# Attention block on eight cores: one PSUM bank per tile for the closing chain, value spreading and one norm on GpSimd, reordered engine programs

## The diff under test

All steps of a tile's closing chain use that tile's own bank (`CHAIN_BANK`), except the gate projection (`GATE_BANK`). ScalarE copies the values of two tiles in one instruction to `v_raw`, and GpSimd multiplies them by the mask into their diagonals (`spread`), in place of four ScalarE copies each. GpSimd also splits the queries of tile 1 by head (`heads`) in one instruction, in place of four on ScalarE, and norms tile 1 (`norm1(1)`), which VectorE did. The load of `qkv_sb` is issued by SyncE once the first tile of x has arrived, where ScalarE issued it at the start. The call orders of all four engine programs change. The diff is cut to its core; in the parts left out the bank names are replaced, and the rest of the ScalarE and VectorE programs is reordered in the way that TensorE's below shows.

```diff
+NORM1_POOL = 1
...
+        v_raw = sb("v_raw", [P, 2, 2 * P])
...
-        ATTN_BANK = (X, X, S0, S2)
-        WO_BANK = (Y, Y, S1, S3)
-        N2_BANK = (X, X, S0, S2)
-        UP_BANK = (Y, Y, S1, S3)
-        GATE_BANK = (X, X, S0, S2)
-        DOWN_BANK = (Y, Y, S1, S3)
-        X2T_BANK = (X, X, S0, S2)
-        SPEC2_BANK = (Y, Y, S1, S3)
+        CHAIN_BANK = (Y, TURN_BANK, S0, S2)
+        GATE_BANK = (X, X, S1, S3)
...
+            sp.wait_ge(x_in[0], 16)
+            sp.dma_start(qkv_sb[:], qkv).then_inc(qkv_in, 16)
...
+            def heads(k):
+
+                pool.wait_ge(roped_pool[0], k)
+                lo, hi = UNITS[k]
+                shape = [P, TJ * (hi - lo), 4, BQ]
+                src = rope[:, 0, cols(k)].rearrange("p (j n) -> p j n", n=BQ)
+                g.tensor_tensor(q_heads[:, TJ * lo:TJ * hi], src.unsqueeze(2).to_broadcast(shape),
+                                qmask.unsqueeze(1).unsqueeze(3).to_broadcast(shape), ALU.mult).then_inc(heads_pool, 1)
+
+            def spread(n):
+
+                pool.wait_ge(v_out, n + 1)
+                shape = [P, 2 * TJ * QUADS, 4, HD]
+                dst = v_heads[:, 2 * TJ * n:2 * TJ * (n + 1)].rearrange("p j i (c e) -> p (j i) c e", c=4)[:, :, :, 0:HD]
+                src = v_raw[:, n].rearrange("p (a d) -> p a d", d=HD)
+                g.tensor_tensor(dst, src.unsqueeze(2).to_broadcast(shape),
+                                vmask.unsqueeze(1).unsqueeze(3).to_broadcast(shape), ALU.mult).then_inc(vbd_ready, 1)
...
             ones_columns()
             power(1)
+            power(2)
+            norm1(1)
             residual_input(0)
-            power(2)
             residual_input(1)
             norm1(2)
-            residual_input(2)
             rope_both()
-            residual_input(3)
+            heads(1)
+            spread(0)
             rope_one(0)
             rope_one(1)
+            residual_input(2)
+            residual_input(3)
+            spread(1)
             residual_sum(0)
             norm2(0)
-            gate(0)
-            power_2(0)
             residual_sum(1)
             norm2(1)
+            gate(0)
             residual_sum(2)
             residual_sum(3)
             gate(1)
+            power_2(0)
...
-            act.dma_start(qkv_sb[:], qkv).then_inc(qkv_in, 16)
...
-            def spread_values(n, c):
+            def values_out(n):
                 act.wait_ge(v_mm, (2, 3)[n])
-                src = V_BANK[n][:, 0:2 * P].rearrange("p (a d) -> p a d", d=HD)
-                dst = v_heads[:, 2 * TJ * n:2 * TJ * (n + 1)].rearrange("p j i (c e) -> p (j i) c e", c=4)
-                activation(dst[:, :, c, 0:HD], src, ACT.Copy, scale=vmask[:, c:c + 1]).then_inc(vbd_ready, 1)
+                activation(v_raw[:, n], V_BANK[n][:, 0:2 * P], ACT.Copy).then_inc(v_out, 1)
...
             turned_x(0)
+            turned_x(1)
             centred_x()
             sines()
-            turned_x(1)
             act.preload_act_table_set("natural_log_exp_and_others")
             act.wait_ge(consts_dve, 5)
+            x_ln(0)
             square()
-            x_ln(0)
-            x_ln(1)
             x_exp(0)
+            turned_x(2)
             mag_ln(0)
             centred_weights()
             mag_exp(0)
-            turned_x(2)
+            x_ln(1)
+            x_exp(1)
             x_ln(2)
-            x_exp(1)
             square(1)
-            x_exp(2)
...
             exp(0, 0)
-            spread_values(0, 0)
+            values_out(0)
             exp(0, 1)
             normedT(2)
             exp(0, 2)
             exp(0, 3)
-            split_heads(1, 0)
-            split_heads(1, 1)
-            split_heads(1, 2)
-            split_heads(1, 3)
-            spread_values(0, 1)
-            spread_values(0, 2)
-            spread_values(0, 3)
             split_heads(2, 0)
             split_heads(2, 1)
+            values_out(1)
             split_heads(2, 2)
-            split_heads(2, 3)
-            o_copy(0)
             exp(1, 0)
             exp(1, 1)
             exp(1, 2)
             exp(1, 3)
-            spread_values(1, 0)
-            spread_values(1, 1)
-            spread_values(1, 2)
-            spread_values(1, 3)
-            attn_T(0)
+            split_heads(2, 3)
+            o_copy(0)
             exp(2, 0)
...
-            norm1(1)
...
-                pe.wait_ge(*((yn_dve, k + 1) if k < 2 else (yn_pool, 1)))
+                pe.wait_ge(*((yn_dve, k + 1) if k < NORM1_POOL else (yn_pool, k + 1 - NORM1_POOL)))
...
-                    pe.wait_ge(heads_act, 7)
+                    pe.wait_ge(heads_pool, 1)
                 if g == 2:
                     pe.wait_ge(roped_pool[1], 1)
-                    pe.wait_ge(heads_act, 11)
+                    pe.wait_ge(heads_act, 7)
...
                 pe.wait_ge(o_out, t + 1)
-                if t > 0:
-                    pe.wait_ge(attn_done, t)
+                if t == 0:
+                    pe.wait_ge(vbd_ready, 2)
+                    pe.wait_ge(rot_out[0], 2)
+                    pe.wait_ge(rot_out[1], 2)
+                if t == 1:
+                    pe.wait_ge(rot_out[1], 3)
+                if t == 2:
+                    pe.wait_ge(exp_done, QUADS * (NG - 1) + 1)
+                if t == 3:
+                    pe.wait_ge(exp_done, QUADS * (NG - 1) + 3)
...
             def attn_T(t):
                 pe.wait_ge(attn_done, t + 1)
+                transposes(CHAIN_BANK[t], attn, t, t + 1, attnT_mm)
+
+            def project_out(t):
+                pe.wait_ge(attnT_out, t + 1)
                 if t == 0:
-                    pe.wait_ge(rot_out[1], 3)
...
             keep_warm(5, OUT_BANK)
             turned_x(0)
             keep_warm(2, S3)
-            centred_x()
             turned_x(1)
             keep_warm(2, S3)
+            centred_x()
+            turned_x(2)
             spectral_first()
             keep_warm(1, S3)
             centred_weights()
             keep_warm(2, S3)
-            turned_x(2)
             spectral(1)
             spectral(2)
             mask(0, 0)
...
             score(3)
-            normed2T(0)
-            weigh(4)
-            hidden(0)
+            weigh(5)
             shift(3, 0)
+            attn_T(0)
+            weighedT(1)
             shift(3, 1)
+            mask(4, 0)
             shift(3, 2)
             shift(3, 3)
-            mask(4, 0)
-            weigh(5)
             mask(4, 1)
+            attn_T(1)
             mask(4, 2)
-            hidden_gate(0)
+            project_out(0)
             mask(4, 3)
             score(4)
             weigh(6)
-            project_down(0)
             shift(4, 0)
+            weigh(7)
             shift(4, 1)
             shift(4, 2)
-            turned_x2(0)
-            weigh(7)
-            spectral_2(0)
+            weighedT(2)
+            normed2T(0)
             shift(4, 3)
-            weighedT(1)
+            project_out(1)
             weigh(8)
-            attn_T(1)
-            weighedT(2)
+            hidden(0)
             weigh(9)
-            project_out(1)
+            hidden_gate(0)
             attn_T(2)
             weighedT(3)
+            normed2T(1)
             project_out(2)
             attn_T(3)
-            normed2T(1)
+            hidden(1)
             project_out(3)
-            hidden(1)
+            project_down(0)
+            hidden_gate(1)
             normed2T(2)
-            hidden_gate(1)
+            turned_x2(0)
             hidden(2)
             normed2T(3)
             hidden_gate(2)
             hidden(3)
+            spectral_2(0)
             project_down(1)
             hidden_gate(3)
             turned_x2(1)
             project_down(2)
             spectral_2(1)
+            project_down(3)
             turned_x2(2)
-            project_down(3)
+            turned_x2(3)
             spectral_2(2)
-            turned_x2(3)
             spectral_2(3)
```

## The computation

```python
def spectral(x):                       # theta, phi and their noise: 128 x 128
    real = x @ cos(theta + theta_noise)
    imag = x @ sin(phi + phi_noise)
    return sqrt(real * real + imag * imag)

x = x + 0.5 * spectral(layernorm(x))   # x: (8, 512, 128)
y = layernorm(x)
h = y + attention(layernorm(y) * g1 + b1)          # 16 heads of 8, rotary, causal, window of 128
z = layernorm(h) * g2 + b2
x = x + h + (silu(z @ w1) * (z @ w3)) @ w2         # hidden width 352
x = x + 0.5 * spectral(layernorm(x))
```

## Baseline

| | us |
|---|---|
| median of 3 runs | 69.38 |
| lowest to highest | 68.79 to 69.40 |
| the profiled execution | 69.92 |
| its span, slowest core | 68.0 |
| TensorE busy | 58.2 (85%) |
| VectorE busy | 49.0 (72%) |
| ScalarE busy | 46.7 (69%) |
| GpSimd busy | 17.9 (26%) |

### Profiler output for the unedited kernel

How to read it: one execution, slowest core, us unless ns; L and a number is a source line. 1 busy time by engine, 2 the same in 40 slices (tenths; PEclk the granted TensorE clock), 3 DMA queues, 4 the chain that set the end, 5 groups by cost and what they waited for, 6 DMA issues and landing times.

```text
span 68.0 us, 1878 instructions; the slowest of 8 cores (66.0 to 68.0 us)
## 1 busy us (share of the span) xinstructions
PE 58.2 (85%) x729; PEld 43.5 (64%) x729; DVE 49.0 (72%) x132; ACT 46.7 (69%) x136; POOL 17.9 (26%) x38
## 2 busy tenths in 40 slices
PE   0869979798999999999999999999975999999400
PEld 0316537274876787886789788899743999866100
DVE  1219514489899998999999997999496356784540
ACT  0702999969489999966720991499347498998850
POOL 5601602631698440000340005002046105002000
PEclk9999999999999999999999999999999559999995
DMA  0784089100000000000000000000100000000111
GB/s 0 148 220 155 2 275 338 78 0 0 10 10 0 0 10 0 0 10 0 0 0 0 10 0 0 0 0 10 39 0 0 0 0 0 0 10 0 39 39 39
DMA packets 1720, 2.45 MB, mean 36 GB/s; under 512 B 176, under 2 KB 1200, under 8 KB 1712
## 3 DMA queue, kind: packets, MB, share of 16 engines
q1 hardware_dynamic: 1424, 1.70, 8.0%
q10 hardware_dynamic: 288, 0.63, 3.7%
HBM read 2.07 MB, written 0.26 MB: 34 GB/s over the span
## 4 chain that ended last, share of the span: by engine, by line
PE 56%; ACT 16%; DVE 14%; DMA 6%; issue 3%; POOL 1%; DVEq 0%
PE ps L1015 12%; PE ps L1056 6%; PE ps L981 6%; DMA xt<-x 6%; PE ps L992 6%; PE ps L928 5%; ACT mag L336 4%; PE ps L1061 4%; PE ps L1067 4%; PE ps L883 3%; DVE prob_T L717 3%; ACT ln_var L336 3%; DVE nmax L707 2%; PE ps L960 2%; PE ps L1025 2%
## 5 line engine op out<-in xcount | busy, mean ns | idle before, releaser
L336 ACT ACTIVATE prob<-ps 128x480 f32<-128x480 f32 (+1 forms) x20 | 10.5, 578 | 5.8 <-PE ps L992 5.8
L707 DVE TENSOR_REDUCE nmax<-ps 128x3 fp32r<-128x480 f32 (+1 forms) x20 | 12.0, 654 | 0.8 <-PE ps L981 0.6
L717 DVE STREAM_TRANSPOSE prob_T<-prob 128x480 f32<-128x480 f32 (+1 forms) x20 | 12.3, 657 | 0.2
L1015 PE MATMUL ps<-prob_T,v_heads 128*36 128x96 f32 (+3 forms) x256 | 9.7, 227 | 0.1
L1015 PEld LDWEIGHTS ps<-prob_T,v_heads 128*36 128x36 f32 x256 | 8.8, 113 | 1.2 <-issue 0.5
L878 PE MATMUL ps<-ident_b 128*128 128x512 bf16 x17 | 6.7, 513 | 1.9 <-POOL ident_b L244 1.9
L992 PE MATMUL ps<-nmax,ident_r 128*128 128x480 f32 (+1 forms) x20 | 7.4, 432 | 0.1
L336 ACT ACTIVATE ln_var<-mv,const_col 128x1 f32<-128x1 f32 (+1 forms) x17 | 4.6, 289 | 2.4 <-DVE mv L632 2.3
L981 PE MATMUL ps<-rope,q_heads 32*128 32x160 f32 (+4 forms) x128 | 5.6, 304 | 0.0
L981 PEld LDWEIGHTS ps<-rope,q_heads 32*128 32x128 f32 x128 | 4.4, 185 | 0.9 <-ACT q_heads L336 0.3
L1056 PE MATMUL ps<-n2T,late_sb 128*128 128x128 f32 x24 | 4.6, 342 | 0.3 <-ACT n2T L336 0.3
(11 more groups left out here) (100 smaller groups left out, 115.5 us busy)
## 6 DMA issues: line engine op xcount, KB each, us to landing
late_sb<-late SPq DMA_DIRECT2D x1, 640.0 KB, 5.9
cos_sin<-tables SPq DMA_DIRECT2D x1, 512.0 KB, 4.7
qkv_sb<-qkv ACTq DMA_DIRECT2D x1, 358.0 KB, 5.3
raw<-angles ACTq DMA_DIRECT2D x1, 256.0 KB, 4.3
out<-x SPq DMA_DIRECT2D x4, 64.0 KB, 1.5
xt<-x SPq DMA_DIRECT2D x2, 64.0 KB, 4.3
xt<-x SPq DMA_DIRECT2D x1, 128.0 KB, 5.2
```

The lines of the kernel that those rows point to most:

```text
L336: return nc.scalar.activation(*a, **k)
L707: v.tensor_reduce(nmax[:, g, i, 0:n], SCORE_BANK[i][:, 0:n * cs].rearrange("p (j c) -> p j c", c=cs), AX, ALU.max, negate=True).then_inc(m ...
L717: v.transpose(dst, src).then_inc(turned, 1)
L1015: ins = mm(dst, v_heads[:, j, 2 * a + b, :], turned_blocks(2 * a + b, col, high - low), start=(j == first), stop=True, skip_group_check=True)
```

## A guess before measuring

The prediction took TensorE to bound the attention loop and the order of hand-offs between four engines the tail. It summed 2.0 + 0.4 - 0.9 = 1.5 us saved and forecast 67.8 us, range 66.2 to 69.6.

## Measured

The kernel needs nearly the same time, 0.39% less.

| | before | changed |
|---|---|---|
| median of 22 runs each | 69.39 us | 69.03 us |
| lowest of them | 68.79 us | 68.96 us |
| ratio, 95% interval | | 0.9961 [0.9946, 0.9976] |
| spans of the eight cores, profiled run | 66.0 to 68.0 us | 66.2 to 67.0 us |

The change saves 0.3 to 0.4 us of 69, where 1.6 us was forecast; the time lies inside the range given, 66.2 to 69.6 us. Ratios are of fast runs alone: in some executions, whatever the kernel, the cores of a die show a lower clock and the time is some per cent longer, as in one of the 22 before (74.57 us).

What follows compares the result with a forecast made beforehand.

Steps and rivals of the forecast that it cites:

- 2.4 us had been counted: First scores to end of weighing: 2.0 us from the loop's end plus 0.4 us from work given to GpSimd.
- 2.0 us would come off its end: Attention loop, TensorE full: with tile 0's steps moved out, the weighing was to end 2.0 us earlier.
- the 2.8 us out and 0.4 us in: TensorE in the loop: tile 0's down-projection, gate, spectral matmuls and second transpose leave (2.8); tile 1's output projection enters (0.4).
- 0.4 us from ScalarE's work given to GpSimd: Group 1's head split becomes one GpSimd multiply, eight value spreads two copies: 0.4 us gained before the first weighing.
- 0.2 us for tile 1's norm on GpSimd: Tile 1's normalisation on GpSimd: 0.80 instead of 0.34 us, 0.2 us of it lost on the path.
- 0.7 us for the sine: Head: centring after second transpose and two warm-up matmuls, sine after the centring copy; 0.7 us lost.
- A tail that loses half a microsecond to ScalarE's extra work and regains it from the clock: Tail after the last weighing: half a microsecond lost to added ScalarE work, as much regained from a higher clock.
- 2.3 had been counted: ScalarE in the tail: about 3.5 us more from tile 0's gating and spectral part, less 1.2 already done for tile 1.
- The 1.5 us of the sum: Whole kernel: 2.0 + 0.4 - 0.9 = 1.5 us saved, the 0.9 being sine delay and tile 1's norm.

## Review

### Why the prediction was wrong

The main cause: between the first scores and the end of the weighing the changed kernel gains only 0.3 us, where 2.4 us had been counted. The tail gains another 0.2 us and no longer has cores at half the clock, and the reordered head gives 0.82 us back. With the centring matmul and its copy alone put back ahead of the second transpose the changed kernel took 68.21 us, against 69.03. The kernel before with only six warm-up matmuls added in its tail took 68.78, against 69.4 to 69.5, so that the clock is worth 0.6 to 0.7 us by the medians (the interval of that ratio allows 0.6 to 1.3). From the first scores to the last addition cores with full clock took 48.29 us, against 48.82, 0.53 less. By the medians these three come to what was measured: 0.53 + 0.6 or 0.7 - 0.82 is 0.3 or 0.4 us.

The difference of the two kernels just named, 0.57 us, is near those 0.53, but that proves less than it seems. In the kernel with the early load of the weights pack and the busy tail, the first scores began at 15.49 to 16.15 us over the eight cores; in the one with the late load, at 15.24 to 15.62. That steadier head, and the 0.2 us that the changed kernel spends outside its longest span, pull in opposite directions, and no run separates them. No run takes the new banks apart from the new order either, so that what gave the tail its 0.2 us stays open.

- **The attention loop was taken to be limited by TensorE, full at 5.41 us of 5.50, so that 2.0 us would come off its end with tile 0's gate, down projection and spectral part: the step that failed.** The loop as a whole, from the first scores to the end of the weighing, went from 32.39 to 32.09 us. Three errors lie in it. First, "full" was read from the busy time of matmuls, 5.41 us of 5.50; the weight loads filled only 4.15 of those 5.50 us. The Trainium skill warns of it in "Perfetto Trace Analysis", section "Identifying the Most-Contended Engine": the busy share of matmuls is no good measure of how near TensorE is to its limit, because pipelined instructions look smaller in the trace, and the share of the weight loads is one of the two to use instead. The trace agrees: by matmuls the loop before was 99% full (32.14 of 32.39 us), by loads 81% (26.27), and by loads it is 77% full now. Second, less left than the 2.8 us out and 0.4 us in that were counted: from the third scores on, loads fell from 16.98 to 15.72 us, by 1.26 and not 2.4. The four steps of tile 0 that left hold about 1.9 us of loads, and besides tile 1's projection tile 0's turn moved in, 0.4 us that had not been counted. Third, only about half of what left came back: the stretch shrank by 0.67 us (20.31 to 19.64). With 1.94 us of further loads left out of the weighing it shrank by another 0.97; with 2.1 us less work for VectorE by only 0.15, so that VectorE's maxima are not what held it.
- **Where the other half goes.** TensorE's program is in order, and its waits grew. From the third scores to the end of the weighing, the time in which it loaded no weights went from 3.33 to 3.92 us. From the second scores on it waited 1.4 us for exponentials ahead of the masks (0.4 before) and 0.7 us for the output copies (0.2 before). The weighings were also spread unevenly: three stood between the third and fourth scores, a stretch that took 0.77 us longer than before, and one between the fourth and fifth, 1.05 us shorter; before, it was two and two. With two and two again in the changed kernel, the two stretches together took 11.09 us instead of 11.51, but the last one 0.26 us more, and the kernel took 69.05 us, against 69.03. What sets the length of the lightly loaded stretches stays open.
- **0.4 us from ScalarE's work given to GpSimd: wrong sign.** The first two groups took 0.37 us longer. GpSimd had the heads of tile 1 split at 21.59 us (1.04 us) and the first values spread at 23.44 (1.89 us), ahead of the first weighing at 25.23. So the 0.34 us that TensorE had waited for ScalarE's head split ahead of the second scores is gone. But TensorE's own order took its place: both projections of tiles 2 and 3 stand ahead of these scores in both kernels, and the changed one also calls the first mask of the second group ahead of the second shift. That mask waits for the first exponential, and the shift, the next exponential and the copy of the normed input come later by it: the projections start 4.87 us behind the first scores instead of 4.73, which is 0.14 of the 0.18 us that this group lost. That is read from the traces; no run tested it.
- **0.2 us for tile 1's norm on GpSimd: not seen.** From the sine to the first scores the kernel before takes 9.6 us on six cores and up to 10.0 on the others, the changed one 9.4 us on six and 9.6 on two.
- **0.7 us for the sine, delayed by the centring matmul that now follows the second transpose and two warm-up matmuls: right,** 0.82 measured, by the way that was named: the angles were ready at 5.68 us, and ScalarE stood idle 0.86 us for that matmul.
- **A tail that loses half a microsecond to ScalarE's extra work and regains it from the clock: the gain right in kind, the loss not seen.** On cores with full clock the tail went from 16.43 to 16.20 us, although ScalarE's work in it rose from 13.13 to 14.38, by 1.25 us where 2.3 had been counted. The clock is worth more than half a microsecond: the two cores whose clock fell had tails of 17.25 and 17.29 us. From 49 to 52 us TensorE is now busy 2.78 us of 3.00 on every core, instead of 1.68 on most, and the clock reads 1.00 on all. Since the slowest of eight cores is timed, two such cores are enough.

In the sum: 2.0 us counted for the end of the loop and 0.4 for ScalarE's relief, against 0.3 measured for both. That is 2.1 us too much. (The 1.5 us of the sum taken off 69.38 would give 67.9, where 67.8 was written.) The tail and the clock, counted at nothing together, gave 0.2 and 0.6 to 0.7 us.

### What to carry to other kernels

Judge how full TensorE is by its weight loads, not by its matmuls, and don't count on getting back all that is taken from an in-order program: here it was about half (0.67 of 1.26 us and 0.97 of 1.94), and that only within the stretch. When the slowest of eight cores is timed, look at all eight: a gap in which the clock falls on two of them costs about as much as if it fell on all. A warm-up or filler matmul ahead of a step on the path is a delay, even where it looks like idle time.

### What the runs showed that I had not expected

- The drop of the clock differs from core to core in the same program. In the 20 runs of the kernel before beside the experiments, 2 to 7 of the eight cores had a mean clock below 0.97; in 22 runs of the changed kernel none had.
- The changed head starts its sine at a different time on each core. Where the second pair of warm-up matmuls took 1.06 us, the sine started at 6.85 us (core 5); where it took 0.82 us, at 6.56 us (core 2); where it took 0.59 us, at 6.15 us (core 4). The granted clock reads 1.00 on all three. With the centring matmul ahead of that pair, seven of eight cores started the sine at 5.93 to 5.99 us, and the spans lay within 0.3 us of each other (65.8 to 66.1).
- The late load of the weights pack goes with an earlier and steadier input. In the profiled runs of the five kernels that have it, the first transpose of x began at 4.01 to 4.10 us on all 40 cores and the angles were ready by 5.96 us. In the two kernels that load the pack at the start, three of 16 cores began at 4.26 to 4.81 us, and the angles were ready as late as 6.67 us. No run moves this load alone.
- GpSimd's multiply by a broadcast mask took 1.89 us for 1,024 columns and 1.04 us for 512, while its plain addition of 256 columns took 0.72 us.
